# Context attention in pairs of heads, with the mask added by VectorE and both halves of the softmax normalised by ScalarE

## Chip, core and metric

One core of one Trainium2 chip. The time is the device time of one execution in microseconds, and the profile is of one execution of the whole program on that core. The engines are TensorE (PE; its weight loads are listed as PEld), VectorE (DVE), ScalarE (ACT), GpSimd (POOL) and SyncE (SP).

## What is computed

A two-layer transformer block on `x` of 4 x 256 x 256 and a context of 4 x 64 x 256, all float32. The program runs five parts one after the other: `layer0_attention`, `layer0_ffn`, `layer1_ctx_attention`, `layer1_attention`, `layer1_moe`. The change is in the third alone:

```python
q = rms_norm((x @ wq).reshape(B, L, 16, 128), q_norm_w)        # B = 4, L = 256
k = rms_norm((x @ wk).reshape(B, L, 4, 128), k_norm_w); v = (x @ wv).reshape(B, L, 4, 128)
k_ctx = rms_norm((h_ctx_kv @ wk_ctx)..., k_norm_w); v_ctx = (h_ctx_kv @ wv_ctx)...   # T = 64
q = q * cos + rotate_half(q) * sin; k = k * cos + rotate_half(k) * sin
scores = q @ concat([k_ctx, k]) / sqrt(128) + mask             # no mask on the context, causal on the rest
out = softmax(scores) @ concat([v_ctx, v]);  return out @ wo
```

Four query heads share one key and value head.

## The kernel before

`layer1_ctx_attention` (L731) has a program for each engine, written out by hand; semaphores tie them together, and every engine takes its instructions in the order written. The outer loop runs over N = 16 **groups** (a batch element and a key head), n = 0 to 15; the inner one over the four heads j of the group, one **slot** for each. Groups 1 to 14 are a hardware loop (`Fori`). Every float32 operand of a matmul is held as a high and a low float16 half, and each product takes three passes (`PASSES`): ScalarE copies the high half out of PSUM, VectorE then subtracts it for the low half.

What a head goes through, with the engine and the function:

- PE `q_project` (L823): 12 matmuls of 128 columns, two row tiles of one head. `q_rows` are two buffers in banks 0 and 4.
- ACT `q_squares` (L974): two squares of 128 columns with their sum; POOL `q_inv` (L1230) makes the root of it by a power. DVE `q_rope` (L1114): two products of 256 columns, out of PSUM; POOL `rope_sum` adds them.
- PE `q_turn`: two transposes. ACT `q_hi` and DVE `q_lo` (L1124): 256 columns each, into `qkT`.
- PE `score` (L846): row tile 0 has 192 columns (128 causal, 64 context), row tile 1 has 320; bank 2. A matmul of `ident_bf` by `causal_bf` puts the mask into each diagonal block first. Row tile 0 is two pieces in each pass, so 11 matmuls with the masks.
- DVE `row_max` (L1130): the negated maximum of the 192 and of the 320 columns out of PSUM (L1134), then `exp_bias` (L1138), the product of the two maxima with the two roots in `rq`.
- ACT `exponent` (L991): two exponentials out of PSUM bank 2 into `prob`, with `row_sum`.
- DVE `row_inv` (L1140): the reciprocal (L1145), then the 320 columns of `prob` times it (L1148). ACT `prob_norm` (L1001): the 192 columns.
- PE `prob_turn`: four transposes into bank 3. ACT `prob_hi`, DVE `prob_lo` (L1152): 512 columns.
- PE `attend` (L882): 12 matmuls. ACT `out_hi` (L1024), DVE `out_lo` (L1158, instruction L1161): 256 columns. PE `out_project`: 6 matmuls, gathered over the four heads.

In slot j the engines work on several heads at once. VectorE's order is written in its `slots` (L1164): `row_max(j+1)`, `prob_lo(j)`, `q_lo(j+2)`, in slot 2 also `k_lo` (the keys of the next group), `q_rope(j+3)`, `row_inv(j+1)`, `out_lo(j)`, then in slot 0 `k_rows` (five products for the keys) and in slot 1 `v_lo` (three subtractions for the values). ScalarE's (L1036): `prob_hi(j)`, `q_hi`, in slot 2 `k_hi`, `exponent(j+1)`, in slot 0 `q_hi` instead at this place and `k_squares`, in slot 1 `v_hi`, then `prob_norm(j+1)`, `out_hi(j)`, `q_squares`, `piece_hi`. TensorE's (L907): `score(j+1)`, `prob_turn(j)`, `kv_project` of the next group in slots 0 and 1, `q_turn(j+2)`, `out_project(j-1)`, `q_project` for the next group, `attend(j)`. GpSimd also splits the weights of the next part (`split_piece`, L1256) while the loop runs.

## Time and profile before

| | |
|---|---|
| runs | 855.28 us median of 3 (852.56 to 855.56) |
| the profiled execution | 853.88 us, its span 852.1 us (1.8 us lie around it) |
| part of the span in this loop | about 108 to 446 us: first score matmul to last `group_out` |
| busy over the whole span | PE 84%, DVE 85%, ACT 65%, POOL 63% |

Durations in the rows overlap on one engine, as the next instruction starts before the last has ended; what an instruction takes of its engine is read from start to start. "Idle before" is the time in which the engine had nothing running, with the instruction that ended it. Part 2 of the page, the span in 40 slices, shows the granted TensorE clock at 9 tenths or more in all slices of the loop.

### The profile page before, as it was taken

How to read it: one execution, taken by the hardware profiler on the slowest of the kernel's cores; microseconds unless marked ns; L12 is line 12 of the kernel's file. 1: busy time of each engine (PE TensorE's matmuls, PEld its weight loads, DVE VectorE, ACT ScalarE, POOL GpSimd, SP SyncE). 2: the span in 40 equal slices, each digit the busy share in tenths (PEclk: the TensorE clock that was granted, in tenths of full speed). 3: DMA queues.
4: the chain of work that ended last, by engine and by line, in shares of the span. 5: the costliest groups of instructions: out<-in, count | busy, mean ns of one | idle time of the engine just before them, and what ended most of it. 6: DMA issues, size and time to landing. Idle time of an engine off the chain costs nothing. (4 is left out here: it accounts for less than half of the span.)

```text
span 852.1 us, 26127 instructions
## 1 busy us (share of the span) xinstructions
PE 715.2 (84%) x7477; PEld 597.5 (70%) x7477; DVE 721.1 (85%) x1856; ACT 551.1 (65%) x1683; POOL 533.1 (63%) x660
## 2 busy tenths in 40 slices
PE   2244489999999999999965799999999999994777
PEld 1033477777777777777744688888888888883455
DVE  5988678888888888888867899999999999996687
ACT  4551367887888888778863466766666666664623
POOL 4641256777677777667753877777777777774232
PEclk9998699999999999999997999999999999998789
DMA  8300100000000000000004000000000000000000
GB/s 299 98 1 13 32 2 27 25 25 25 25 25 25 25 25 25 25 25 25 25 26 112 7 9 7 6 6 6 6 6 9 9 6 6 6 7 26 1 26 26
DMA packets 32270, 23.55 MB, mean 28 GB/s; under 512 B 6768, under 2 KB 30448, under 8 KB 31728
## 3 DMA queue, kind: packets, MB, share of 16 engines
q1 hardware_dynamic: 32240, 23.17, 9.4%
q8 instruction: 16, 0.26, 0.1%
q14 instruction: 14, 0.11, 0.0%
HBM read 22.11 MB, written 1.05 MB: 27 GB/s over the span
## 5 line engine op out<-in xcount | busy, mean ns | idle before, releaser
L1383 PE MATMUL ps<-w_fqkv,hT 128*128 (+1 forms) x768 | 141.7, 277 | 5.5 <-DVE vpair L1589 3.9
L1386 PE MATMUL ps<-w_fqkv,hT 128*128 (+1 forms) x768 | 136.3, 222 | 0.0
L1717 POOL TENSOR_TENSOR rope_a<-qk_raw,tab_cos 128x512 f32<-128x512 f32 x64 | 81.6, 1274 | 44.2 <-DVE qk_raw L1582 43.0
L1724 POOL TENSOR_TENSOR rope_a<-rope_a,rope_b 128x512 f32<-128x512 f32 x64 | 81.4, 1272 | 34.5 <-DVE rope_b L1599 34.5
L1383 PEld LDWEIGHTS ps<-w_fqkv,hT 128*128 (+1 forms) x768 | 76.0, 99 | 17.2 <-DVE vpair L1589 3.4
L997 ACT ACTIVATE prob<-ps,exp_bias,small 128x192 f32<-128x192 f32 (+1 forms) x128 | 71.2, 560 | 18.3 <-DVE exp_bias L1138 16.3
L1247 POOL TENSOR_TENSOR rope_b<-rope_b 128x256 f32<-128x256 f32 x64 | 46.6, 728 | 50.7 <-DVE rope_b L1122 50.7
L1386 PEld LDWEIGHTS ps<-w_fqkv,hT 128*128 (+1 forms) x768 | 76.0, 99 | 2.3
L888 PE MATMUL ps<-probT,vpair 128*128 128x128 f16 (+1 forms) x768 | 64.1, 233 | 11.6 <-DVE probT L1155 10.2
L888 PEld LDWEIGHTS ps<-probT,vpair 128*128 (+1 forms) x768 | 52.8, 98 | 20.2 <-DVE probT L1155 17.9
L1509 ACT ACTIVATE prob<-ps,neg_max 128x128 f32<-128x128 f32 (+1 forms) x128 | 52.7, 417 | 16.5 <-DVE neg_max L1614 15.5
L1501 ACT ACTIVATE qkT<-ps 128x512 f16<-128x512 f32 x64 | 38.2, 597 | 38.8 <-PE ps L1399 38.7
L861 PE MATMUL ps<-kT,qkT 128*128 (+2 forms) x576 | 63.3, 238 | 0.0
L1599 DVE TENSOR_TENSOR rope_b<-qk_raw,tab_sin 128x512 f32<-128x512 f32 x64 | 60.3, 942 | 0.0
L1582 DVE SCALAR_TENSOR_TENSOR qk_raw<-w_xkv,ps 128x512 f32<-128x512 f32 x64 | 43.7, 683 | 17.9 <-PE ps L1386 15.8
L830 PE MATMUL ps<-w_xq_moe,hT 128*128 (+1 forms) x768 | 55.2, 222 | 0.0
L901 PE MATMUL ps<-w_xo,oT 128*128 (+1 forms) x384 | 53.4, 274 | 2.0 <-DVE oT L1161 0.9
L1452 PE MATMUL ps<-w_fo,oT 128*128 (+1 forms) x384 | 52.4, 273 | 1.1 <-DVE oT L1638 1.1
L830 PEld LDWEIGHTS ps<-w_xq_moe,hT 128*128 (+1 forms) x768 | 48.8, 99 | 1.6
L1134 DVE TENSOR_REDUCE neg_max<-ps 128x1 f32<-128x192 f32 (+1 forms) x128 | 47.9, 416 | 1.8 <-PE ps L861 0.4
L1235 POOL TENSOR_TENSOR small<-small,neg_half 128x2 f32<-128x2 f32 x64 | 45.2, 707 | 5.0
L1161 DVE TENSOR_TENSOR oT<-ps,oT 128x256 f16<-128x256 f32 x64 | 27.2, 425 | 24.4 <-ACT oT L1028 24.4
(230 smaller groups left out, 2254.9 us busy)
## 6 DMA issues: line engine op xcount, KB each, us to landing
w_fo<-in_L_xattn_wq SPq DMA_DIRECT2D x2, 1024.0 KB, 10.7
w_fo<-in_L_xattn_wo SPq DMA_DIRECT2D x2, 1024.0 KB, 5.4
piece<-in_L_ffn_wq SPq DMA_DIRECT2D x16, 128.0 KB, 2.2
piece<-in_L_ffn_wk SPq DMA_DIRECT2D x16, 128.0 KB, 2.3
piece<-in_L_ffn_wv SPq DMA_DIRECT2D x16, 128.0 KB, 2.2
piece<-in_L_ffn_wo SPq DMA_DIRECT2D x16, 128.0 KB, 2.3
piece<-in_L_ffn_we SPq DMA_DIRECT2D x32, 64.0 KB, 1.8
x<-in_x SPq DMA_DIRECT2D x1, 1024.0 KB, 5.7
```

The lines of the kernel that those rows point to most:

```text
L830: last = nc.tensor.matmul(q_rows[j % 2][:, P * t:P * t + P], hT[:, a, c, bass.ds(b * S + t * P, P)], m.w_xq[:, w, c, bass.ds(h * HD, HD)], ...
L861: last = nc.tensor.matmul(bank(2, at, at + width), m.qkT[:, j % 2, a, P * t:P * t + P], m.kT[:, n % 2, w, k0:k0 + width], start=False, sto ...
L888: last = nc.tensor.matmul(ps_o[:, o0:o0 + w_], m.vpair[:, n % 2, a, t], m.probT[:, j % 2, w, p0:p0 + w_], start=(t == 2 and i == 0), stop= ...
L901: last = nc.tensor.matmul(bank(5, 256 * t, 256 * t + 256), m.oT[:, j % 2, a, P * t:P * t + P], m.w_xo[:, w, h], start=(j == 0 and i == 0 a ...
L997: nc.scalar.activation(m.prob[:, j % 2, a0:a1], bank(2, a0, a1), ACT.Exp, bias=m.exp_bias[:, j % 2, t:t + 1], scale=rq[:, j, t:t + 1], acc ...
L1383: nc.tensor.matmul(bank(j % 2, 256 * t, 256 * t + 256), rows, m.w_fqkv[:, w, c, 0:2, bass.ds(h * HD, HD)], start=(c == 0 and i == 0), stop ...
L1386: last = nc.tensor.matmul(bank(2, P * t, P * t + P), rows, m.w_fqkv[:, w, c, 2, bass.ds(h * HD, HD)], start=(c == 0 and i == 0), stop=(c = ...
L1452: last = nc.tensor.matmul(bank(6, 256 * t, 256 * t + 256), m.oT[:, j % 2, a, P * t:P * t + P], m.w_fo[:, w, h], start=(j == 0 and i == 0 a ...
L1509: nc.scalar.activation(m.prob[:, j % 2, a0:a1], bank(4, a0, a1), ACT.Exp, bias=m.neg_max[:, j % 2, t:t + 1], accum_out=m.row_sum[:, j % 2, ...
L1599: nc.vector.tensor_tensor(by_half(m.rope_b[:, j % 2]), by_half(qk_raw[j % 2])[:, :, ::-1, :], m.tab_sin[:].rearrange("p t k (a d) -> p (t ...
L1717: nc.gpsimd.tensor_tensor(m.rope_a[:, j % 2], qk_raw[j % 2], m.tab_cos[:].rearrange("p t k d -> p t (k d)"), ALU.mult).then_inc(s["ra"], 1)
L1724: nc.gpsimd.tensor_tensor(m.rope_a[:, j % 2], m.rope_a[:, j % 2], m.rope_b[:, j % 2], ALU.add).then_inc(s["rope"], 1)
```

## The change

The query side works on pairs of heads: `q_project` gives 512 columns (two row tiles of two heads) as 12 matmuls of 256 columns, in two halves that are called from different slots; squares, ropes, sums, transposes and halves are done once a pair. The squares are written out (512 columns) and VectorE sums them. `kT` holds the keys a second time (448 columns, `k_turn` has four transposes), so that the scores of row tile 0 are one piece of 192 columns: 6 matmuls a head, and no mask matmuls. VectorE adds the mask to the scores and takes the maximum in one instruction, which writes the masked scores into `prob`; the exponentials then read `prob` and not PSUM. ScalarE normalises both halves, 192 and 320 columns. The loop runs over groups 1 to 13, and group 14 stands written out behind it. GpSimd builds the mask once.

```diff
-    kT = sb("kT", [P, 2, 2, 320], F16)
+    mask = sb("mask", [P, 4 * P])
+    max_gate = sb("max_gate", [P, 1])
+    kT = sb("kT", [P, 2, 2, 448], F16)
...
+            def q_project(n, jp, t):
...
+                for c in range(C):
+                    for i, (a, w) in enumerate(PASSES):
+                        last = nc.tensor.matmul(q_rows[jp][:, 256 * t:256 * t + 256],
+                                                hT[:, a, c, bass.ds(b * S + t * P, P)],
+                                                m.w_xq[:, w, c, bass.ds(h * HD, 2 * HD)],
+                                                start=(c == 0 and i == 0), stop=(c == C - 1 and i == 2))
...
-                for t, diagonal, spans in ((0, 0, ((0, 64, 128), (128, 0, 64))), (1, 384, ((192, 0, 320),))):
-
-                    nc.tensor.matmul(bank(2, diagonal, diagonal + P), m.ident_bf[:], m.causal_bf[:],
-                                     start=True, stop=False, skip_group_check=True)
+                for t, (a0, a1) in enumerate(halves_of_scores):
...
+                        last = nc.tensor.matmul(bank(2, a0, a1), m.qkT[:, j // 2, a, q0:q0 + P],
+                                                m.kT[:, n % 2, w, P * t:P * t + a1 - a0], start=(i == 0), stop=(i == 2),
...
-                for t in range(2):
-                    last = nc.scalar.activation(junk[t], q_rows[j % 2][:, P * t:P * t + P], ACT.Square,
-                                                scale=MEAN_SQ, accum_out=rq[:, j, t:t + 1])
+                nc.scalar.activation(squares, q_rows[jp], ACT.Square, scale=MEAN_SQ).then_inc(s["sq"], 1)
...
-                    nc.scalar.activation(m.prob[:, j % 2, a0:a1], bank(2, a0, a1), ACT.Exp,
+                for t, (a0, a1) in enumerate(halves_of_scores):
+                    nc.scalar.activation(m.prob[:, j % 2, a0:a1], m.prob[:, j % 2, a0:a1], ACT.Exp,
...
-                nc.scalar.activation(m.prob[:, j % 2, 0:192], m.prob[:, j % 2, 0:192], ACT.Copy,
-                                     scale=m.inv_sum[:, j % 2, 0:1]).then_inc(s["norm0"], 1)
+                for t, (a0, a1) in enumerate(halves_of_scores):
+                    nc.scalar.activation(m.prob[:, j % 2, a0:a1], m.prob[:, j % 2, a0:a1], ACT.Copy,
+                                         scale=m.inv_sum[:, j % 2, t:t + 1]).then_inc(s["norm"], 1)
...
+                nc.vector.tensor_tensor(qa[jp], rows, tabq_cos, ALU.mult).then_inc(s["ra"], 1)
+                nc.vector.tensor_tensor(halves(qb), swap_halves(rows), halves(tabq_sin), ALU.mult).then_inc(s["rb"], 1)
+                done(dve, s["exp"], 4 * kp - 4)
+                sums = rq[:, 2 * jp:2 * jp + 2].rearrange("p h t -> p t h")
+                nc.vector.tensor_reduce(sums, squares.rearrange("p (t h d) -> p t h d", t=2, h=2), AX.X,
+                                        ALU.add).then_inc(s["sqs"], 1)
...
+                done(dve, s["pT"], k - 1)
+                nc.vector.memset(m.max_gate[:], 0.0)
+                for t, (a0, a1) in enumerate(halves_of_scores):
+                    nc.vector.tensor_tensor_reduce(m.prob[:, j % 2, a0:a1], bank(2, a0, a1), m.mask[:, a0:a1], 1.0, -3e38,
+                                                   ALU.add, ALU.max,
+                                                   m.neg_max[:, j % 2, t:t + 1]).then_inc(s["max"], 1)
                 dve.wait_ge(s["max"], 2 * k + 2)
-                dve.wait_ge(s["rq"], k + 1)
-                nc.vector.tensor_tensor(m.exp_bias[:, j % 2], m.neg_max[:, j % 2], rq[:, j], ALU.mult).then_inc(s["bias"], 1)
+                dve.wait_ge(s["rq"], 2 * n + j // 2 + 1)
+                nc.vector.scalar_tensor_tensor(out=m.exp_bias[:, j % 2], in0=m.neg_max[:, j % 2], scalar=-1.0,
+                                               in1=rq[:, j], op0=ALU.mult, op1=ALU.mult).then_inc(s["bias"], 1)
...
-                dve.wait_ge(s["inv"], k + 1)
-                nc.vector.tensor_scalar(m.prob[:, j % 2, 192:512], m.prob[:, j % 2, 192:512],
-                                        m.inv_sum[:, j % 2, 1:2], None, ALU.mult, ALU.add,
-                                        accum_out=m.norm_sum[:, j % 2, 0:1]).then_inc(s["norm1"], 1)
...
-                    if not (last and j >= 1):
-                        q_rope(n + (j + 3) // 4, (j + 3) % 4)
+                    if j % 2 and not last:
+                        q_rope(n + 1, j // 2)
```

In VectorE's `slots`, `q_lo` of a pair now stands in slots 0 and 2, `q_rope` of a pair in slots 1 and 3; in ScalarE's, `q_hi` in slots 0 (behind the exponentials) and 2, `q_squares` in slots 0 and 2. In TensorE's, `q_turn` stands in slots 0 and 2, and each slot has one half of a pair's `q_project`.

VectorE, slot 1 in the loop, from the bias of the exponentials to the end of the slot's part on the output. Before:

```order
L1138 TENSOR_TENSOR exp_bias<-neg_max,small 128x2
L1155 TENSOR_TENSOR probT<-ps,probT 128x512
L1127 TENSOR_TENSOR qkT<-ps,qkT 128x256
L1118 ISA
L75 REGISTER_ALU
L1121 TENSOR_TENSOR rope_b<-ps,tab_cos 128x256
L1122 TENSOR_TENSOR rope_b<-ps,tab_sin 128x256
L1145 RECIPROCAL inv_sum<-row_sum 128x2
L1148 TENSOR_SCALAR prob,norm_sum<-prob,inv_sum 128x320
L1161 TENSOR_TENSOR oT<-ps,oT 128x256
```

And with the change, from the maximum on (L1143 is the add with its maximum, two rows for each half):

```order
L1141 MEMSET max_gate 128x1
L1143 ISA prob,neg_max<-ps,mask 128x192
L1143 ISA neg_max 128x1
L1143 ISA prob,neg_max<-ps,mask 128x320
L1143 ISA neg_max 128x1
...
L1148 SCALAR_TENSOR_TENSOR exp_bias<-neg_max,small 128x2
L1160 TENSOR_TENSOR probT<-ps,probT 128x512
...
L1123 TENSOR_TENSOR rope_b<-ps,tab_cos 128x512
L1124 TENSOR_TENSOR qk_raw<-ps,tab_sin 128x512
...
L1127 TENSOR_REDUCE small<-xn 128x2x2
...
L1155 RECIPROCAL inv_sum<-row_sum 128x2
L1166 TENSOR_TENSOR oT<-ps,oT 128x256
```

Nothing stands any more between the reciprocal and the output's low half; the ropes are of 512 columns, with a sum behind them.

ScalarE, the end of the same slot. Before:

```order
L966 ACTIVATE vpair<-ps 128x256
L1005 ACTIVATE prob<-prob,inv_sum 128x192
L1028 ACTIVATE oT<-ps 128x256
```

With the change:

```order
L976 ACTIVATE vpair<-ps 128x256
L1011 ACTIVATE prob<-prob,inv_sum 128x192
L1011 ACTIVATE prob<-prob,inv_sum 128x320
L1034 ACTIVATE oT<-ps 128x256
```

The second normalisation has come between the first one and the output's high half; this is so in all four slots.

## Rows read from the trace of the kernel before

**Rows 1.** Timeline of ScalarE, `k_hi` of groups 2 and 15 (start us, us, ..., [idle before]).

```profile
146.47 0.44 ACT L972 ACTIVATE kT<-ps 128x320 f32 x1 [0.71 <-PE ps L819]
...
420.49 0.44 ACT L972 ACTIVATE kT<-ps 128x320 f32 x1 [0.69 <-PE ps L819]
```

**Rows 2.** Windows, one group: PE, PEld, DVE, ACT, POOL busy, granted clock, DMA.

```profile
293.85:314.90 21.05, 20.04 (x231) 16.68 (x228) 17.83 (x54) 16.83 (x63) 14.71 (x25) 1.00 0.09 25
```

**Rows 3.** Timeline of VectorE, slot 3 of that group, then pieces of slots 0 and 1.

```profile
297.56 0.75 DVE L1134 TENSOR_REDUCE neg_max<-ps 128x1 f32<-128x192 f32 x2
298.34 0.54 DVE L1138 TENSOR_TENSOR exp_bias<-neg_max,small 128x2 f32<-128x2 f32 x1
298.80 0.68 DVE L1155 TENSOR_TENSOR probT<-ps,probT 128x512 f16<-128x512 f32 x1
299.40 0.41 DVE L1127 TENSOR_TENSOR qkT<-ps,qkT 128x256 f16<-128x256 f32 x1
299.74 0.41 DVE L1121 TENSOR_TENSOR rope_b<-ps,tab_cos 128x256 f32<-128x256 f32 x1
...
300.40 0.15 DVE L1145 RECIPROCAL inv_sum<-row_sum 128x2 f32<-128x2 f32 x1
300.58 0.55 DVE L1148 TENSOR_SCALAR_CACHE_REDUCE prob<-prob,inv_sum 128x320 f32<-128x320 f32 x1
301.05 0.08 DVE L1148 DVE_READ_ACCUMULATOR prob<-prob,inv_sum 128x1 f32 x1
301.34 0.42 DVE L1161 TENSOR_TENSOR oT<-ps,oT 128x256 f16<-128x256 f32 x1 [0.20 <-ACT oT L1028]
301.87 0.76 DVE L1134 TENSOR_REDUCE neg_max<-ps 128x1 f32<-128x192 f32 x2
...
304.89 0.42 DVE L1127 TENSOR_TENSOR qkT<-ps,qkT 128x256 f16<-128x256 f32 x1 [1.28 <-ACT qkT L989]
...
307.57 0.86 DVE L1100 SCALAR_TENSOR_TENSOR xn<-ps,small,rope_a 128x128 f32<-128x128 f32 x3
...
308.86 0.75 DVE L1134 TENSOR_REDUCE neg_max<-ps 128x1 f32<-128x192 f32 x2
...
313.22 0.61 DVE L1087 SCALAR_TENSOR_TENSOR vpair<-ps,vpair 64x128 f32 x2
...
314.20 0.74 DVE L1134 TENSOR_REDUCE neg_max<-ps 128x1 f32<-128x192 f32 x2
```

**Rows 4.** Timeline of ScalarE, slot 3 of the same group.

```profile
298.92 0.51 ACT L997 ACTIVATE prob<-ps,exp_bias,small 128x192 f32<-128x192 f32 x1
...
299.42 0.61 ACT L997 ACTIVATE prob<-ps,exp_bias,small 128x320 f32<-128x320 f32 x1
299.92 0.20 ACT L997 ACTIVATION_READ_ACCUMULATOR prob<-ps,exp_bias,small 128x1 f32 x1
300.58 0.46 ACT L1005 ACTIVATE prob<-prob,inv_sum 128x192 f32<-128x192 f32 x1 [0.46 <-DVE inv_sum L1145]
300.94 0.36 ACT L1028 ACTIVATE oT<-ps 128x256 f16<-128x256 f32 x1
```

**Rows 5.** Groups by line, shapes apart: xcount, busy us, mean ns, idle before.

```profile
L1034 ACT ACTIVATE qk_raw<-ps 128x512 f32<-128x512 f32 x16 | 9.6, 598 | 1.1 <-PE ps L901 1.1
L1517 ACT ACTIVATE prob<-prob,inv_sum 128x128 f32<-128x128 f32 x64 | 25.8, 402 | 18.1 <-DVE inv_sum L1622 16.4
L1509 ACT ACTIVATE prob<-ps,neg_max 128x128 f32<-128x128 f32 x64 | 23.5, 368 | 16.5 <-DVE neg_max L1614 15.5
L665 DVE TENSOR_REDUCE small<-w_fqkv 128x1 f32<-128x512 f32 x4 | 2.5, 676 | 0.0
```

**Rows 6.** The line of the bias of the exponentials: shortest, median, longest, in ns.

```profile
L1138 DVE TENSOR_TENSOR exp_bias<-neg_max,small x64: 160/453/674, 110.7 to 438.8; 128x2 f32<-128x2 f32 x64
```

**Rows 7.** Timeline of TensorE, slots 2 and 3 of the same group.

```profile
295.02 1.00 PE L888 MATMUL ps<-probT,vpair 128*128 128x256 f16 x12 [0.43 <-DVE probT L1155]
...
297.95 0.82 PE L901 MATMUL ps<-w_xo,oT 128*128 x6
298.60 0.83 PE L830 MATMUL ps<-w_xq_moe,hT 128*128 x12
```

More of the change, by code:

```diff
@@ L275, in _build @@
     m.ln_turn = ln_turn
+    m.mask = mask
+    m.max_gate = max_gate
     m.meanvar = meanvar
@@ L817, in k_turn @@
                 pe.wait_ge(s["vlo"], 3 * n + 3)
[L818 to L819 removed]
+                for t, at in ((0, 128), (1, 64), (1, 256), (2, 384)):
+                    last = nc.tensor.transpose(bank(6, at, at + P), k_a[:, t], m.ident)
                 last.then_inc(s["kT"], 1)
[L822 to L834 removed]
@@ L836, in q_turn @@
-            def q_turn(n, j):
-                k = 4 * n + j
-                pe.wait_ge(s["rope"], k + 1)
-                done(pe, s["qhi"], k)
-                done(pe, s["qlo"], k)
-                for t in range(2):
-                    last = nc.tensor.transpose(bank(1, P * t, P * t + P), qa[j % 2][:, t], m.ident)
+            def q_project(n, jp, t):
+                b, h = n // G, (n % G) * G + 2 * jp
+                kp = 2 * n + jp
+                if t == 0:
+                    done(pe, s["ra"], kp - 1)
+                    done(pe, s["rb"], kp - 1)
+                for c in range(C):
[4 more added lines that the diff above has]
+                                                start=(c == 0 and i == 0), stop=(c == C - 1 and i == 2))
+                if t == 1:
+                    last.then_inc(s["q"], 1)
@@ L843, in q_turn @@
+            def q_turn(n, jp):
+                kp = 2 * n + jp
+                pe.wait_ge(s["rope"], kp + 1)
+                done(pe, s["qhi"], kp)
+                done(pe, s["qlo"], kp)
+                for hp in range(2):
+                    for t in range(2):
+                        at = 256 * hp + P * t
+                        last = nc.tensor.transpose(bank(1, at, at + P), qa[jp][:, 2 * t + hp], m.ident)
                 last.then_inc(s["qT"], 1)
@@ L954, in k_squares @@
                 for t in range(3):
-                    last = nc.scalar.activation(junk[2 + t], ps_kv[:, t], ACT.Square, scale=MEAN_SQ,
+                    last = nc.scalar.activation(junk[t], ps_kv[:, t], ACT.Square, scale=MEAN_SQ,
                                                 accum_out=rk[:, t:t + 1])
@@ L1038, in slots @@
                     prob_hi(n, j)
-                    if j != 0 and not (last and j >= 2):
-                        q_hi(n + (j + 2) // 4, (j + 2) % 4)
                     if j == 2 and not last:
+                        q_hi(n + 1, 0)
                         k_hi(n + 1)
@@ L1053, in slots @@
                     out_hi(n, j)
-                    if not last:
-                        q_squares(n + 1, j)
+                    if j % 2 == 0 and not last:
+                        q_squares(n + 1, j // 2)
                     if j == 0 and not first:
@@ L1208, in _ @@
             k_lo(0)
[L1209 to L1210 removed]
+            dve.wait_ge(s_mask, 3)
             row_max(0, 0)
@@ L1289, in _ @@
             m.ln_rstd(pool, ln, tiles)
+            nc.gpsimd.memset(m.mask[:], 0.0).then_inc(s_mask, 1)
+            pool.wait_ge(s_mask, 1)
+            nc.gpsimd.tensor_copy(m.mask[:, 0:128], m.cst("causal")).then_inc(s_mask, 1)
+            nc.gpsimd.tensor_copy(m.mask[:, 384:512], m.cst("causal")).then_inc(s_mask, 1)
             nc.gpsimd.memset(eps, 1e-6).then_inc(s_pre, 1)
```

202 lines of the change are left out of this document (88 added, 114 removed).

## The prediction

> **What bounds the kernel now.** I first looked for the length of one group. `k_hi` runs once a group; from group 2 to group 15 it starts 273.94 us and 13 groups later [rows 1], so a group takes 21.07 us and the loop, some 15.5 such groups, most of the stretch from 108 to 446 us. What a group gains or loses counts about 15 times.
>
> Next the busy time in one group [rows 2]: PE 20.04 of 21.05 us, DVE 17.83, ACT 16.83, POOL 14.71, at full granted clock. That looks like a kernel bound by TensorE. But PE's busy time counts matmuls that stand in the pipeline: twelve matmuls of 128 columns cover 0.83 us [rows 7], the last of them 0.22 us long, so they follow each other every 0.055 us and take 0.66 us. And PE waits in front of `attend` for VectorE's `prob_lo`, 0.43 us in slot 2 [rows 7]. The next view is therefore VectorE's timeline, read from start to start [rows 3]. In slot 3 it goes: the two maxima 0.78, bias 0.46, `prob_lo` 0.60, `q_lo` 0.34, two ropes 0.66, reciprocal 0.18, the normalisation of 320 columns with a wait of 0.20 behind it 0.76, `out_lo` with the wait for the next scores 0.53. Sum 4.31 us, the distance of the two maxima. Four such slots are 17.24; slot 0 has besides a wait of 1.28 us in front of `q_lo` and `k_rows` (1.29 from start to start), slot 1 has `v_lo` (0.98), slot 2 `k_lo`, some 0.40 as an instruction of 320 columns. Together 21.2 us, against 21.07 measured. So the group is as long as **VectorE's list with its few waits**; PE fits into it. What matters is what the change does to that list, and to what VectorE waits for inside it.
>
> The important wait is the one in front of `out_lo`. It needs ScalarE's `out_hi`, which is written behind `prob_norm`, which needs the reciprocal. In slot 3 ScalarE starts the 192 columns at 300.58 and `out_hi` 0.36 later, which ends 0.36 after that [rows 4]. VectorE normalises its 320 columns in that time, and only 0.20 us are left as a wait [rows 3].
>
> **The change, part by part, for one group.**
>
> *The common part of a slot.* (a) The memset of one column has no row that fits; I bound it by nothing and by the 0.15 us of the reciprocal of two columns [rows 3], and take 0.07, the middle. (b) The add with its maximum reads PSUM and a mask. Nearest is the maximum alone, 0.75 us for both in a row [rows 3]: the second begins 0.27 after the first and takes 0.48. A reading of the sum behind it is 0.08 [rows 3]. I take 0.27 + 0.48 + 0.08 + 0.03 for the hand-over = 0.86, against 0.78. The other bound is an instruction with an accumulated result, 0.55 for 320 columns against 0.48 [rows 3]: 0.07 more for each half, 0.13 a slot. I take the low one, as the long one also reads a scale by partition. (c) The bias has the same two small operands in SBUF as before: 0.16 at best, median 0.45 [rows 6]. It is long where GpSimd is busy, and GpSimd gets less to do here, so I take 0.40 and keep 0.16 and 0.60 for the range. (d) `prob_lo` stays 0.60, (e) the reciprocal 0.18. (f) Now ScalarE normalises both halves before `out_hi`. The 192 columns give way after 0.36 [rows 4]; from 0.40 for 128 columns [rows 5] and 0.46 for 192 [rows 4], 320 take 0.56 and give way after 0.46. Together 0.82. (g) `out_hi` 0.37 and 0.03 for the hand-over, (h) `out_lo` 0.34. Sum 0.07 + 0.86 + 0.40 + 0.60 + 0.18 + 0.82 + 0.40 + 0.34 = **3.67 us**. In (f) and (g) VectorE now stands still, about 1.2 us in each slot: its own 320 columns, which covered this time, are gone, and it has nothing else written there. Four slots: 14.68.
>
> *What lies between `prob_lo` and the reciprocal.* A rope of 512 columns out of PSUM costs what `prob_lo` costs, 0.60 from start to start. The sum over the 512 squares is like L665, 0.68 for 512 [rows 5], so also 0.60. Slots 1 and 3: 3 x 0.60 = 1.80 each, 3.60. In slot 2 `q_lo` 0.60 and `k_lo` with 448 columns 0.53: 1.13. In slot 0 `q_lo` waits as before: the exponentials take 1.20 from start to the last reading [rows 4], `q_hi` with 512 columns 0.60 (L1034) [rows 5] comes behind them, `prob_lo` covers about 0.55 of it, so a wait of some 1.25 and then 0.60: 1.85. `k_rows` and `v_lo` stay, 2.27. These sum to 8.85.
>
> *Period:* 14.68 + 8.85 = **23.5 us** against 21.07, +2.45 a group. Where did VectorE's savings go? It loses 4 x 0.55 of normalising, but the time is waited for all the same, and longer by the second ScalarE instruction; half the calls of ropes and halves save their fixed 0.08 only, and the squares' sum adds 1.20 a group.
>
> *The exponentials* now read SBUF. L1517 (SBUF, a scale by partition, 128 columns) takes 0.40 and L1509 (PSUM, an exponential with a bias by partition) 0.37 [rows 5], so I add 0.03 each. They stand on VectorE's path only in slot 0 (0.06); where there are no ropes they are covered by 1.13 of work and about meet it. *TensorE*: 20 matmuls of scores and 24 of the projection go, one transpose comes. The projection keeps its columns: six matmuls of 256 columns start 0.65 us before the next group of instructions, and twelve of 128 take 0.66 [rows 7], so widening gives nothing. The scores lose 256 columns, 0.11 us a slot by the same rate. All of it lies beside VectorE's list, value 0. In case the cover is wrong it is the second rival. *ScalarE*: four normalisations of 0.46 come, eight small squares become two of 0.50 and four `q_hi` two longer ones. It ends near where it was, under 18 us of the longer group. *GpSimd*: ropes and powers twice instead of four times, each longer; less in all and hidden. The *buffers* change no wait: bank 2 is free after the maxima and no longer after the exponentials, but nobody waited for it in the slots I read.
>
> *Outside the period.* 15 groups x 2.45 = 36.8. In the last group, without ropes, the slot is closed by the exponentials: from the bias's end 1.24 for them, then (e) to (h) and (a) to (c) again, 4.4 us a slot, where before a slot without the ropes was about 0.7 shorter than slot 3: 3 x 0.8 = 2.4. Ahead of the loop two ropes and a sum (1.80) are done twice before the first maximum, instead of three pairs of 0.66 with a `q_lo` more: +1.5. The mask on GpSimd is made while it waits for the first keys. Sum +40.7. From the profiled execution's 853.9 that gives 894.6; the median of the runs is 1.4 above that execution, so I say **896 us**.
>
> **Range.** Low: bias always at 0.16 (-0.96 a group), memset free (-0.28), second normalisation 0.05 cheaper (-0.20): -1.44 x 15 = -22, 874. High: the longer add-maximum (+0.52), memset 0.15 (+0.32), bias 0.60 (+0.80): +1.64 x 15 = +25, 921. The rivals stretch it to 870 to 928.
>
> **Rivals.**
> 1. *The add-maximum runs at half rate*, or in two passes. No row shows this instruction at all; two operands and two results speak for it, against it that L1155, also with PSUM and SBUF as sources, runs at the rate of the maximum [rows 3]. The bare 512 columns are 2 x 0.27 (the difference of 512 and 256 columns in rows 3 is 0.27) = 0.53 a slot, 2.1 a group, 32 us: 928.
> 2. *TensorE was the bound after all*, its 95% [rows 2] meaning what it says. Then 4 x 0.11 for the columns go, and with them stalls of issue that 44 fewer matmuls avoid: some 0.5 a group. 15 x 0.95 = 14: 840. It decides if VectorE's idle time ahead of `out_lo` stays at 0.2 and the group is as long as PE's own list. The Trainium skill ("TensorE: Matmul & The Clock Gate", Back-to-back issue gap) puts the spacing in a real kernel at about 81 ns for 128 columns and 131 ns for 512. By that rule, estimated, 24 matmuls of some 98 ns for 48 of 81 would save 1.5 us a group more and this rival would give 817. Here the twelve of 128 columns are 55 ns apart [rows 7], so this trace doesn't follow it.
> 3. *Even*: the wait ahead of `out_lo` is there, but the bias is short and ropes overlap better than I think, so that all of it sums to nothing: 855. Even my low bound has +1.0 a group, so this needs two errors.
>
> **Chances.** The forecast with its range 0.82, rival 1 0.09, rival 2 0.06, rival 3 0.03. A measurement of this kernel tells about 0.5%, 4.3 us, from no change. So faster 0.06, same 0.03, slower 0.91.
>
> **What the changed profile would show.** `k_hi` every 23.5 us, PE's busy time down to some 17 to 18 of it with waits for `prob` ahead of `prob_turn`. VectorE idle 1.1 to 1.3 us ahead of `out_lo`, released by ScalarE's `out_hi`, in all four slots: this is the step on which all rests. Ropes and the sum of squares at about 0.68 each, L1143 at 0.35 and 0.48 with a short reading each, the second normalisation at 0.56. Granted clock still full in the loop, the two later parts as long as before. Wrong it would be if the idle time ahead of `out_lo` is under half a microsecond, if L1143 takes twice its maximum's time, or if a group is under 21 us.

## The result, and the profile after

The changed kernel takes 899.89 us (median of 4, 895.61 to 900.34), the kernel before 855.02 in the same rounds: ratio 1.0516, 95% interval 1.0482 to 1.055. The change costs 45 us. The profiled execution is the shortest of the four, 895.61 us with a span of 893.8, that is 41.7 us more than that of before; the other three lie 4 to 5 us above it.

The page's first lines (span; busy time of each engine):

```profile
span 893.8 us, 24053 instructions
PE 709.1 (79%) x6789; PEld 575.9 (64%) x6789; DVE 702.7 (79%) x1859; ACT 566.1 (63%) x1491; POOL 512.4 (57%) x567
```

PE and DVE now have 79% each, where they had 84 and 85%. Only ScalarE has more to do than before (551.1 us on the page of before, now 566.1); the two fuller engines have less, and wait more. `k_hi` of groups 2 and 15 in ScalarE's timeline, the same places as in [rows 1]:

```profile
151.34 0.54 ACT L982 ACTIVATE kT<-ps 128x448 f32 x1 [0.80 <-PE ps L825]
...
459.83 0.54 ACT L982 ACTIVATE kT<-ps 128x448 f32 x1 [0.78 <-PE ps L825]
```

That is 308.49 us for 13 groups, **23.73 us a group** against 21.07. The last `k_hi` is 39.3 us later than before, of the 41.7. One group as a window, against [rows 2]:

```profile
294.01:317.75 23.74, 19.49 (x186) 15.30 (x185) 16.62 (x54) 17.79 (x51) 13.36 (x19) 1.00 0.08 22
```

DVE's busy time fell by 1.2 us while the group became 2.7 us longer. VectorE's timeline for slot 3 shows how, beside [rows 3], and then the marks of slots 0 and 1:

```profile
297.76 0.35 DVE L1143 CUSTOM_DVE_ANT_0 prob<-ps,mask 128x192 f32<-128x192 f32 x1
297.78 0.06 DVE L1141 MEMSET max_gate<- 128x1 f32 x1
298.03 0.08 DVE L1143 DVE_READ_ACCUMULATOR2_ANT neg_max<- 128x1 f32 x1
298.03 0.48 DVE L1143 CUSTOM_DVE_ANT_0 prob<-ps,mask 128x320 f32<-128x320 f32 x1
...
298.56 0.56 DVE L1148 SCALAR_TENSOR_TENSOR exp_bias<-neg_max,small 128x2 f32<-128x2 f32 x1
299.05 0.68 DVE L1160 TENSOR_TENSOR probT<-ps,probT 128x512 f16<-128x512 f32 x1
299.65 0.67 DVE L1123 TENSOR_TENSOR rope_b<-ps,tab_cos 128x512 f32<-128x512 f32 x1
300.24 0.68 DVE L1124 TENSOR_TENSOR qk_raw<-ps,tab_sin 128x512 f32<-128x512 f32 x1
300.84 0.67 DVE L1127 TENSOR_REDUCE small<-xn 128x4 f32<-128x512 f32 x1
301.44 0.15 DVE L1155 RECIPROCAL inv_sum<-row_sum 128x2 f32<-128x2 f32 x1
302.83 0.42 DVE L1166 TENSOR_TENSOR oT<-ps,oT 128x256 f16<-128x256 f32 x1 [1.24 <-ACT oT L1034]
...
303.49 0.36 DVE L1143 CUSTOM_DVE_ANT_0 prob<-ps,mask 128x192 f32<-128x192 f32 x1
...
306.82 0.69 DVE L1133 TENSOR_TENSOR qkT<-ps,qkT 128x512 f16<-128x512 f32 x1 [1.66 <-ACT qkT L995]
...
310.46 0.35 DVE L1143 CUSTOM_DVE_ANT_0 prob<-ps,mask 128x192 f32<-128x192 f32 x1
...
316.78 0.35 DVE L1143 CUSTOM_DVE_ANT_0 prob<-ps,mask 128x192 f32<-128x192 f32 x1
```

Read from maximum to maximum, slot 3 is 5.73 us (4.31 before), slot 0 6.97 and slot 1 6.32. After the reciprocal nothing runs for 1.24 us. ScalarE's and TensorE's timelines of the same stretch say what is done in that time:

```profile
301.62 0.91 ACT L1011 ACTIVATE prob<-prob,inv_sum 128x192 f32<-128x192 f32 x2 [1.10 <-DVE inv_sum L1155]
302.43 0.36 ACT L1034 ACTIVATE oT<-ps 128x256 f16<-128x256 f32 x1
```

```profile
302.58 0.66 PE L881 MATMUL ps<-const,prob 128*128 128x128 f32 x4 [1.14 <-ACT prob L1011]
...
312.03 0.82 PE L837 MATMUL ps<-w_xq_moe,hT 128*128 x6
312.69 0.99 PE L893 MATMUL ps<-probT,vpair 128*128 128x256 f16 x12
```

ScalarE stood idle for 1.10 us before the reciprocal, normalises both halves in 0.81 from start to start, then makes `out_hi`; VectorE waits for that, and PE waits 1.14 for the same normalisation. The three engines work one after another where before two of them worked at once. Over the whole loop, the groups by line (xcount, busy us, mean ns, idle before):

```profile
L1166 DVE TENSOR_TENSOR oT<-ps,oT 128x256 f16<-128x256 f32 x64 | 27.2, 425 | 79.7 <-ACT oT L1034 79.7
L1143 DVE CUSTOM_DVE_ANT_0 prob<-ps,mask 128x320 f32<-128x320 f32 x64 | 31.1, 486 | 0.0
L1143 DVE CUSTOM_DVE_ANT_0 prob<-ps,mask 128x192 f32<-128x192 f32 x64 | 22.6, 354 | 0.0
L1011 ACT ACTIVATE prob<-prob,inv_sum 128x320 f32<-128x320 f32 x64 | 34.9, 546 | 0.0
```

The wait ahead of `out_lo` is 79.7 us for 64 slots, 1.25 each: it is there in every slot. The add with its maximum takes 0.354 and 0.486 us; its second instruction starts 0.27 us after the first, as that of the bare maximum did, and the short reading runs beside it.

### The profile page after: what moved, and what is told of

The parts are those of the page before. It is cut to its first block and busy times, and to the rows that moved or that the text cites. A ratio compares the mean times of both kernels' runs of the same rounds, so it can differ in the third digit from the quotient of the medians.

```text
span 893.8 us, 24053 instructions
## 1 busy us (share of the span) xinstructions
PE 709.1 (79%) x6789; PEld 575.9 (64%) x6789; DVE 702.7 (79%) x1859; ACT 566.1 (63%) x1491; POOL 512.4 (57%) x567
## 3 DMA queue, kind: packets, MB, share of 16 engines
HBM read 22.11 MB, written 1.05 MB: 26 GB/s over the span
## 5 line engine op out<-in xcount | busy, mean ns | idle before, releaser
L1002 ACT ACTIVATE prob<-prob,exp_bias,small 128x192 f32<-128x192 f32 (+1 forms) x128 | 75.7, 592 | 40.6 <-DVE exp_bias L1148 40.6
L1166 DVE TENSOR_TENSOR oT<-ps,oT 128x256 f16<-128x256 f32 x64 | 27.2, 425 | 79.7 <-ACT oT L1034 79.7
L1011 ACT ACTIVATE prob<-prob,inv_sum 128x192 f32<-128x192 f32 (+1 forms) x128 | 58.0, 500 | 30.9 <-DVE inv_sum L1155 30.0
L1255 POOL TENSOR_TENSOR rope_b<-rope_b,qk_raw 128x512 f32<-128x512 f32 x32 | 40.4, 1264 | 59.4 <-DVE qk_raw L1124 59.4
L881 PE MATMUL ps<-const,prob 128*128 128x128 f32 x256 | 40.6, 281 | 32.8 <-ACT prob L1011 32.7
L868 PE MATMUL ps<-kT,qkT 128*128 (+2 forms) x384 | 54.1, 277 | 11.9 <-DVE kT L1113 10.0
L1281 POOL TENSOR_TENSOR w_fqkv<-xn,w_fqkv 128x256 f32 (+1 forms) x48 | 32.2, 670 | 47.9 <-ACT w_fqkv L1028 43.9
L881 PEld LDWEIGHTS ps<-const,prob 128*128 128x128 f32 x256 | 28.5, 141 | 46.6 <-ACT prob L1011 45.3
```

The costliest lines, as they stand in the source:

```text
L868: last = nc.tensor.matmul(bank(2, a0, a1), m.qkT[:, j // 2, a, q0:q0 + P], m.kT[:, n % 2, w, P * t:P * t + a1 - a0], start=(i == 0), stop= ...
L881: last = nc.tensor.transpose(ps_pT[:, at:at + P], pr[:, src:src + P], m.ident)
L1002: nc.scalar.activation(m.prob[:, j % 2, a0:a1], m.prob[:, j % 2, a0:a1], ACT.Exp, bias=m.exp_bias[:, j % 2, t:t + 1], scale=rq[:, j, t:t + 1],
L1011: nc.scalar.activation(m.prob[:, j % 2, a0:a1], m.prob[:, j % 2, a0:a1], ACT.Copy, scale=m.inv_sum[:, j % 2, t:t + 1]).then_inc(s["norm"], 1)
```

## The experiments

Each time stands beside the kernel before in the same rounds; ratios have 95% intervals. A number of us that an experiment gives back is the difference of two medians, the changed kernel's being 899.89. Periods are mean distances of `k_hi` within the loop, groups 2 to 14; by this measure the changed kernel has 23.78 (its median group, used below, is 23.77) and the kernel before 21.08.

**1. VectorE normalises the 320 columns again**, the rest as changed.

```diff
-                for t, (a0, a1) in enumerate(halves_of_scores):
-                    nc.scalar.activation(m.prob[:, j % 2, a0:a1], ..., scale=m.inv_sum[:, j % 2, t:t + 1])...
+                nc.scalar.activation(m.prob[:, j % 2, 0:192], ..., scale=m.inv_sum[:, j % 2, 0:1])...
...
+                nc.vector.tensor_scalar(m.prob[:, j % 2, 192:512], ..., m.inv_sum[:, j % 2, 1:2], None, ALU.mult,
+                                        ALU.add, accum_out=m.norm_sum[:, j % 2, 0:1])...
```

> The changed kernel, with VectorE normalising the 320 columns of a head again and ScalarE only the 192. My theory (VectorE stands still 1.24 us ahead of out_lo in each slot, because both normalisations now stand on ScalarE ahead of out_hi): the 0.55 us instruction comes back into that time and the wait behind it falls to about 0.2, so reciprocal to out_lo is 0.76 again and not 1.39; 4 x 0.63 = 2.5 us off a group of 23.7, about 21.2, and the kernel at about 862 us. Rival (moving the normalisation is neutral, the pairs and the sum of squares cost the time): a group of 23 or more, 890 us or more.

873.21 us, 1.0238 (1.0189 to 1.0287): 26.7 us back, period 22.1. VectorE's timeline, slot 2:

```profile
305.76 0.55 DVE L1158 TENSOR_SCALAR_CACHE_REDUCE prob<-prob,inv_sum 128x320 f32<-128x320 f32 x1
...
306.52 0.42 DVE L1171 TENSOR_TENSOR oT<-ps,oT 128x256 f16<-128x256 f32 x1 [0.20 <-ACT oT L1034]
307.18 0.06 DVE L1141 MEMSET max_gate<- 128x1 f32 x1 [0.24 <-PE ps L868]
```

The idle time fell to 0.20 in three slots and to 0.48 in slot 0, as the theory has it, and this part of the change is the largest. The size was expected larger, 2.5 us a group against some 1.65. The expectation set 1.39 against 0.76, but 0.76 counts from the normalisation: with the reciprocal it is 0.94 (300.40 to 301.34 in [rows 3]), so a slot could give back 0.45 and four slots 1.8. Of this the 0.48 of slot 0 takes 0.28, and once a group VectorE now meets a wait of 0.24 for the scores behind `out_lo`. The bias became shorter at the same time (rows under experiment 4), which gives some 0.4 back.

**2. `out_hi` ahead of the normalisations.** If the serial stretch is only a matter of ScalarE's order, this should undo it.

```diff
+                    out_hi(n, j)
                     if not (last and j == 3):
                         prob_norm(n + (j + 1) // 4, (j + 1) % 4)
-                    out_hi(n, j)
```

> The changed kernel, with ScalarE's out_hi written ahead of prob_norm in all slots. My theory: VectorE's wait ahead of out_lo goes from 1.24 to near 0; the normalisations then only delay prob_turn, prob_hi and prob_lo, of which VectorE's next maximum and bias cover most. A group of 20 to 21.5 us, 845 to 865 us. In slot 0 out_hi has to wait for an attend that comes late behind kv_project and holds the normalisations up, so some wait is left there. Rival (the chain exponentials, reciprocal, normalisations, transposes, prob_hi, prob_lo is itself as long as the slot, so the wait only moves to prob_lo): a group of 23 or more, 888 us or more.

896.83 us, 1.0484 (1.0459 to 1.0509): 3 us back, hardly clear of the noise, where 35 to 55 were expected. In the groups by line, stretch 150 to 420 us, of this kernel:

```profile
L1163 DVE TENSOR_TENSOR probT<-ps,probT 128x512 f16<-128x512 f32 x45 | 30.8, 685 | 15.4 <-ACT probT L1018 15.4
L1169 DVE TENSOR_TENSOR oT<-ps,oT 128x256 f16<-128x256 f32 x46 | 19.3, 420 | 24.0 <-ACT oT L1034 23.8
L1136 DVE TENSOR_TENSOR qkT<-ps,qkT 128x512 f16<-128x512 f32 x23 | 15.7, 683 | 27.1 <-ACT qkT L995 27.1
L1158 DVE RECIPROCAL inv_sum<-row_sum 128x2 f32<-128x2 f32 x45 | 7.0, 157 | 5.5 <-ACT prob L1002 5.5
```

and the same view and stretch of the changed kernel:

```profile
L1166 DVE TENSOR_TENSOR oT<-ps,oT 128x256 f16<-128x256 f32 x45 | 19.1, 425 | 55.8 <-ACT oT L1034 55.8
L1133 DVE TENSOR_TENSOR qkT<-ps,qkT 128x512 f16<-128x512 f32 x23 | 15.7, 683 | 18.4 <-ACT qkT L995 18.4
```

The wait for `out_hi` falls by 32 us, but 30 come back at three other places: the later normalisation makes `prob_turn`, `prob_hi` and so `prob_lo` late. A part of this is not the order but TensorE's clock. Windows of three groups in a row of this kernel (the granted clock is the number behind the five engines):

```profile
248.27:272.74 24.47, 20.67 (x186) 16.30 (x185) 16.65 (x54) 17.84 (x52) 13.40 (x19) 0.93 0.08 21
272.74:296.93 24.19, 20.40 (x186) 16.27 (x185) 16.65 (x54) 17.85 (x51) 13.40 (x19) 0.93 0.08 22
296.93:319.98 23.05, 19.12 (x186) 15.36 (x185) 16.65 (x54) 17.85 (x51) 13.40 (x19) 1.00 0.08 23
```

So it goes on through the loop: two groups of three hold a fall of the clock and are 1.1 to 1.5 us longer, the third has the full clock and takes 23.05, 0.72 less than a group of the changed kernel. By the groups at full clock the new order would be worth some 11 us in 15 groups (an estimate), not 3. That is still far from 35 to 55, and in a group at full clock the other waits of VectorE give back most of what `out_hi` no longer costs: 6.04 us of waits in all against 6.82. So the rival stated for this run holds, with a smaller loss: turning round two links of the chain moves most of the wait. PE waits for one of them, VectorE for the other.

**3. The same part alone, on the kernel before:** ScalarE normalises both halves there.

```diff
-                nc.scalar.activation(m.prob[:, j % 2, 0:192], ..., scale=m.inv_sum[:, j % 2, 0:1]).then_inc(s["norm0"], 1)
+                for t, (a0, a1) in enumerate(((0, 192), (192, 512))):
+                    nc.scalar.activation(m.prob[:, j % 2, a0:a1], ..., scale=m.inv_sum[:, j % 2, t:t + 1])...
...
-                dve.wait_ge(s["inv"], k + 1)
-                nc.vector.tensor_scalar(m.prob[:, j % 2, 192:512], ..., accum_out=m.norm_sum[:, j % 2, 0:1])...
```

> The kernel before, with the one part alone that ScalarE normalises both halves. My theory: reciprocal to out_lo grows from 0.76 to 1.39 us in slot 3 and by nearly as much in the others, in slots 0 and 1 a little less since 0.5 to 0.6 of wait was there already: +1.8 to +2.5 us a group, 882 to 893 us. Rival (VectorE saves 0.55 and the wait is covered): 855 us, within half a per cent of the kernel before.

868.6 us, 1.0148 (1.0118 to 1.0178), period 21.86: 13 us and not 27 to 38. The wait ahead of `out_lo` did become 1.24 us. Two things are missing. The expectation made the same slip as that of experiment 1: 0.45 a slot, 1.8 us a group, was to be expected. The rest is in the row of the bias (shortest, median, longest):

```profile
L1139 DVE TENSOR_TENSOR exp_bias<-neg_max,small x64: 160/161/495, 110.5 to 451.4; 128x2 f32<-128x2 f32 x64
```

Its median fell from 453 ns [rows 6] to 161 and its mean from 428 to 226, so 0.2 us a slot and 12.9 us in all 64, since it seldom falls on an instruction of GpSimd any more (14 of the 64 take over 0.2 us, 58 before). So the part costs 13 us on one kernel and 27 on the other, and both figures hold a change of the bias: without it they would be some 26 and 21 us (an estimate, with the 6.0 us that the bias lost in experiment 1). What a part costs depends on what the shift does to an instruction that it doesn't touch.

**4. ScalarE sums the squares** in four instructions of 128 columns a pair, VectorE's sum is gone.

```diff
-                nc.scalar.activation(squares, q_rows[jp], ACT.Square, scale=MEAN_SQ).then_inc(s["sq"], 1)
+                for i in range(4):
+                    last = nc.scalar.activation(squares[:, P * i:P * i + P], q_rows[jp][:, P * i:P * i + P], ACT.Square,
+                                                scale=MEAN_SQ, accum_out=rq[:, 2 * jp + i % 2, i // 2:i // 2 + 1])
...
-                nc.vector.tensor_reduce(sums, squares.rearrange(...), AX.X, ALU.add).then_inc(s["sqs"], 1)
```

> The changed kernel, with ScalarE summing the squares in four instructions of 128 columns for a pair, and VectorE's sum of 512 columns gone. My theory: VectorE's list loses 0.60 in slots 1 and 3, 1.2 us a group, and ScalarE's 1.0 us more lies in slots 0 and 2 behind out_hi, where it waits for nothing that VectorE needs soon: 881 us. Rival (ScalarE's extra instructions delay prob_hi and with it prob_lo): 895 to 905 us.

885.63 us, 1.036 (1.0336 to 1.0384): 14.3 us back, period 22.74, which is 1.0 less. Not all of this is the sums. The bias, over the whole loop, of the changed kernel, of experiment 1 and of this one:

```profile
L1148 DVE SCALAR_TENSOR_TENSOR exp_bias<-neg_max,small 128x2 f32<-128x2 f32 x64 | 25.7, 402 | 3.6
L1148 DVE SCALAR_TENSOR_TENSOR exp_bias<-neg_max,small 128x2 f32<-128x2 f32 x64 | 19.7, 308 | 3.6
L1149 DVE SCALAR_TENSOR_TENSOR exp_bias<-neg_max,small 128x2 f32<-128x2 f32 x64 | 18.8, 294 | 3.6
```

It became 6.9 us shorter, 0.4 a group. So of the 1.20 that the two sums take of VectorE about 0.6 counts; the rest returns as a wait for `prob_hi`, 6.1 us ahead of `prob_lo` between 150 and 420 us, 0.5 a group.

**5. The mask by a matmul again**, with the bare maximum, and exponentials out of PSUM.

```diff
+                    nc.tensor.matmul(bank(2, diagonal, diagonal + P), m.ident_bf[:], m.causal_bf[:],
+                                     start=True, stop=False, skip_group_check=True)
...
-                    nc.vector.tensor_tensor_reduce(m.prob[...], bank(2, a0, a1), m.mask[:, a0:a1], 1.0, -3e38, ALU.add, ALU.max, ...)
+                    nc.vector.tensor_reduce(m.neg_max[:, j % 2, t:t + 1], bank(2, a0, a1), AX.X, ALU.max)...
...
-                    nc.scalar.activation(m.prob[:, j % 2, a0:a1], m.prob[:, j % 2, a0:a1], ACT.Exp,
+                    nc.scalar.activation(m.prob[:, j % 2, a0:a1], bank(2, a0, a1), ACT.Exp,
```

> The changed kernel, with the mask put in by TensorE's two matmuls of 128 columns again, the maximum alone on VectorE and the exponentials out of PSUM. My theory: the add with its maximum takes 0.80 us from the first to the bias where the maximum alone takes 0.78, and TensorE has room; so within 5 us of 900, at most some us faster by the exponentials (0.03 each) in slot 0. Rival (the new instruction or the exponentials out of SBUF cost the time): 885 us or less.

897.41 us, 1.05 (1.0477 to 1.0523), period 23.76 against 23.77. The exchange as a whole is neutral: rival 1 has nothing left, and the two matmuls and the PSUM source cost nothing that shows in the sum.

**6. In slot 0 the second pair's `q_turn` and `q_hi` early**, against the 1.66 us ahead of `q_lo`.

```diff
+                    if j == 0:
+                        q_turn(n, 1)
                     prob_turn(n, j)
                     if j == 0 and left >= 1:
                         kv_project(n + 1, 0)
-                    if j == 0:
-                        q_turn(n, 1)
...
+                    if j == 0:
+                        q_hi(n, 1)
                     if not (last and j == 3):
                         exponent(n + (j + 1) // 4, (j + 1) % 4)
-                    if j == 0:
-                        q_hi(n, 1)
```

> The changed kernel, with the transposes of the second pair written ahead of prob_turn and kv_project on TensorE in slot 0, and ScalarE's q_hi of that pair ahead of the exponentials. My theory: of the 1.66 us that VectorE waits ahead of q_lo in slot 0, the turn late behind kv_project and the place of q_hi behind the exponentials are the cause; the exponentials begin 0.5 us later and are then waited for some 0.5 us by the reciprocal. -1.0 to -1.2 us a group, 882 to 886 us. Rival (slot 0 is held by TensorE's own list of 6.1 us with kv_project, or by the normalisations): less than 0.4 us a group, 895 us or more.

893.25 us, 1.0466 (1.0439 to 1.0492), period 23.6: 7 us of the 14 to 18 expected by the medians, and 3 by the spans of the profiled executions (890.6 against 893.8). The wait for `q_hi` is gone and appears further down in the same slot of VectorE's timeline:

```profile
305.29 0.17 DVE L1155 RECIPROCAL inv_sum<-row_sum 128x2 f32<-128x2 f32 x1 [0.36 <-ACT prob L1002]
...
307.74 0.42 DVE L1166 TENSOR_TENSOR oT<-ps,oT 128x256 f16<-128x256 f32 x1 [2.28 <-ACT oT L1034]
```

The exponentials are late now, and with them the reciprocal, the normalisation and `out_hi`. My theory named the wait as the loss; it was only where the loss showed.

**7. Experiments 1 and 4 together:** what is left of the change are the pairs of heads and the mask.

> The changed kernel with two parts undone: VectorE normalises the 320 columns and ScalarE sums the squares. What stays is the pairs of heads, the 192 and 320 columns and the mask on VectorE. By what the two parts gave alone (26.7 and 14.3 us) it is 859 us; my theory allows 856 to 866, no faster than the kernel before, since the pairs save VectorE only 0.08 for each call that is gone and slot 0 still waits for q_hi. Rival (pairs and fewer matmuls were a gain hidden under the two losses): under 850 us.

867.7 us, 1.0155 (1.0133 to 1.0177), period 21.7. The parts don't add up: 26.7 + 14.3 = 41.0 alone, 32.2 together. Of the missing 8.8 us some 5.5 are the bias, which each part alone had shortened (by 6.0 and 6.9 us of busy time) and which both together shorten only once (by 7.4, to 18.3). And the pairs and the mask alone still cost 0.6 us a group. VectorE's waits in the groups by line, stretch 150 to 410 us, of this kernel

```profile
L1172 DVE TENSOR_TENSOR oT<-ps,oT 128x256 f16<-128x256 f32 x48 | 20.4, 425 | 17.6 <-ACT oT L1039 17.6
L1134 DVE TENSOR_TENSOR qkT<-ps,qkT 128x512 f16<-128x512 f32 x25 | 17.1, 682 | 21.9 <-ACT qkT L1001 21.9
L1142 DVE MEMSET max_gate<- 128x1 f32 x48 | 2.8, 59 | 5.4 <-PE ps L868 3.0 <-PE ps L882 2.4
```

and of the kernel before:

```profile
L1161 DVE TENSOR_TENSOR oT<-ps,oT 128x256 f16<-128x256 f32 x50 | 21.2, 425 | 18.4 <-ACT oT L1028 18.4
L1127 DVE TENSOR_TENSOR qkT<-ps,qkT 128x256 f16<-128x256 f32 x49 | 20.2, 412 | 15.5 <-ACT qkT L989 15.5
```

44.9 us of waits against 33.9 in some 12 groups: 0.9 us a group more, for a `q_hi` of 512 columns (0.60) where one of 256 came before, for the scores, and for the transposes of `prob` (L882), which the new maximum has to wait for as it writes into `prob`. A pair saves the fixed part of an instruction and pays with the wait for the larger piece.

**8. The bias by two instructions with a scalar by partition**, on the kernel before. In place of one product of two small tensors:

```diff
-                nc.vector.tensor_tensor(m.exp_bias[:, j % 2], m.neg_max[:, j % 2], rq[:, j], ALU.mult)...
+                for t in range(2):
+                    last = nc.vector.tensor_scalar(m.exp_bias[:, j % 2, t:t + 1], m.neg_max[:, j % 2, t:t + 1],
+                                                   rq[:, j, t:t + 1], None, ALU.mult)
```

> The kernel before, with the bias of the exponentials made by two instructions of one column with a scale by partition, instead of one with two operands in SBUF. My theory: that one instruction takes 0.16 us where GpSimd stands still and up to 0.67 where it works, since both read SBUF; one tensor operand does not wait for GpSimd, so two take 0.30 together, always. VectorE's list is the bound, so 0.1 to 0.15 a slot less, 5 to 9 us in all: 846 to 850 us. Rival (the long ones are no matter of the operands, or each instruction of one column waits as well): 855 us or more.

**848.45 us**, 0.9931 (0.991 to 0.9951), period 20.64. It is the fastest kernel of the study and beats both. The line of the bias:

```profile
L1139 DVE TENSOR_SCALAR exp_bias<-neg_max,small x128: 200/208/216, 110.2 to 433.4; 128x1 f32<-128x1 f32 x128
```

All 128 instructions take 0.20 to 0.22 us, also where GpSimd works; the two of a slot take 0.33 together, where the one instruction had a mean of 0.43.

**9. The same, and the early turn of experiment 6** for the third head.

```diff
+                    if j == 0:
+                        q_turn(n, 2)
                     prob_turn(n, j)
...
-                    if j != 0 and not (last and j >= 2):
+                    if not (last and j >= 2):
                         q_hi(n + (j + 2) // 4, (j + 2) % 4)
...
-                    if j == 0:
-                        q_hi(n, 2)
```

> The kernel before with the bias by two scalar instructions, and in slot 0 the turn of the third head ahead of prob_turn and its q_hi ahead of the exponentials. If slot 0's wait of 1.28 us ahead of q_lo were only the order, it would be 1 us a group less than with the bias alone: 833 to 837 us. By what the same move gave in the changed kernel (the wait came back ahead of out_lo, as attend stands behind kv_project on TensorE) I take 0.3 to 0.5 a group: 841 to 845 us. Rival: all of it comes back, 847 to 850 us.

852.15 us, 0.9969 (0.9957 to 0.9982), 4 us slower than experiment 8. The wait ahead of `q_lo` (16.7 us between 150 and 410 us in experiment 8) is gone, and the one ahead of `out_lo` grows from 19.3 to 35.9. The expectation (841 to 845) missed for the reason of experiment 6, and the time lies above even its rival's 847 to 850.

**10. The scalar bias on the changed kernel.**

```diff
-                nc.vector.scalar_tensor_tensor(out=m.exp_bias[:, j % 2], in0=m.neg_max[:, j % 2], scalar=-1.0, ...)
+                for t in range(2):
+                    last = nc.vector.tensor_scalar(m.exp_bias[:, j % 2, t:t + 1], m.neg_max[:, j % 2, t:t + 1],
+                                                   rq[:, j, t:t + 1], -1.0, ALU.mult, ALU.mult)
```

> The changed kernel with only the bias made by two scalar instructions. The bias has a median of 0.44 us there, two scalars take about 0.30; VectorE waits for the same chain afterwards, so all of it counts: 0.6 a group, 9 us, 889 to 893 us. Rival (it is on no path there): 898 to 901 us.

899.11 us, 1.0522 (1.0498 to 1.0547): nothing gained, and the time agrees with the expectation's other case, but for another reason. `k_hi` in ScalarE's timeline, three groups in a row:

```profile
392.09 0.55 ACT L982 ACTIVATE kT<-ps 128x448 f32 x1 [0.78 <-PE ps L825]
...
415.36 0.55 ACT L982 ACTIVATE kT<-ps 128x448 f32 x1 [0.78 <-PE ps L825]
...
439.86 0.54 ACT L982 ACTIVATE kT<-ps 128x448 f32 x1 [0.78 <-PE ps L825]
```

One group is 23.27 us, 0.50 less than changed, as the theory has it. The next is 24.50, and so on in turn. Windows of the longer one (the clock is the number behind the five engines):

```profile
415.36:425.00 9.64, 7.56 (x68) 5.40 (x66) 6.92 (x24) 7.51 (x20) 5.31 (x8) 1.00 0.00 0
426.40:429.50 3.10, 3.10 (x17) 2.44 (x17) 0.76 (x2) 2.45 (x11) 0.37 (x2) 0.53 0.55 150
429.50:439.86 10.36, 8.93 (x94) 7.45 (x92) 7.45 (x29) 7.29 (x20) 6.80 (x9) 1.00 0.02 6
```

For 3.1 us TensorE has a granted clock of 0.53, about its level of 1.2 GHz, and the transposes and matmuls of that stretch take 1.09, 1.49 and 1.20 us for 0.63, 0.82 and 0.82. This costs 1.2 us every second group and takes the gain back. PE was busy 7.56 of the 9.64 us before. In the profiled execution of the changed kernel every window from one `k_hi` to the next has 1.00 from the second `k_hi` on.

**11. Scalar bias, early turn, and `out_hi` first in slots 1 to 3**, all on the changed kernel. Beside the diffs of experiments 6 and 10:

```diff
+                    if j in (1, 2, 3):
+                        out_hi(n, j)
                     if not (last and j == 3):
                         prob_norm(n + (j + 1) // 4, (j + 1) % 4)
-                    out_hi(n, j)
+                    if j not in (1, 2, 3):
+                        out_hi(n, j)
```

> The changed kernel with the scalar bias, the early turn in slot 0, and out_hi ahead of the normalisations in slots 1, 2 and 3. If the order was the trouble, the three together give 882 us and less. If the second normalisation has lengthened the chain reciprocal, normalisations, transposes, prob_hi, prob_lo, attend itself, moving out_hi gives no more than in slot 2 or 3 some tenths: 880 to 886 us. Clearly under 870 would speak for the order, 880 and more for the chain.

878.52 us, 1.0276 (1.0252 to 1.03), period 22.39, the clock full in the loop. It lies between the two cases. Singly the three edits gave about 1, 7 and (in all four slots) 3 us, together 21. This looks as if each freed the way for the others, but two of the single ones were held back by the fall of the clock. By groups at full clock they are 0.50 (experiment 10), 0.2 (experiment 6) and 0.72 us (experiment 2) shorter than 23.77, in sum 1.4, and together 1.38: they add up. Still 17.6 us stand ahead of `prob_lo`, 26.0 ahead of `out_lo` and 11.1 ahead of the reciprocal between 150 and 410 us. So the better order and the scalar bias recover half of the 45 us. Against the kernel before with the same bias (experiment 8) the distance is still 30 us, and these waits are where it shows.

**12. Experiment 7 with the early turn and the scalar bias.**

> The kernel of the pairs and the mask (VectorE normalises, ScalarE sums the squares), with the early turn and the scalar bias. It was 867.7 us; the bias there has a mean of 0.28 us, so scalars give nothing; the early turn some 6 us. 860 to 864 us, so that the pairs by themselves still cost against the kernel before. Rival (the pairs gain once their wait in slot 0 is gone): under 850 us.

872.24 us, 1.0218 (1.0191 to 1.0246), slower than experiment 7, period 22.16. A miss, for a small part since the two scalar instructions take 0.33 where the bias of experiment 7 has a mean of 0.29: 32 us of waits ahead of `out_lo` between 150 and 420 us, and 8 ahead of `prob_lo`. The best version with pairs is that of experiment 7, 1.55% above the kernel before.

## Why the prediction was right

It said 896 us, in a range of 870 to 928, and the median is 899.89. Step by step:

- **VectorE's list with its few waits bounds the group:** held. Experiment 1 takes waits out of that list, 4 and 8 shorten instructions, and the kernel becomes faster. (The distance in [rows 1] is 274.02 us and not 273.94, so a group of before took 21.08; nothing hangs on it.) It is not the whole truth, as experiments 2, 6 and 9 show: the waits in the list are the ends of a chain through ScalarE and TensorE, and they move but don't vanish when its order is changed.
- **Period 23.5 us:** 23.73. The wait ahead of `out_lo` (about 1.2, in all slots) is 1.25, the normalisations, ropes and sums are within 0.03. Of the slots, 2 was forecast at 4.80 and is 4.73, 3 at 5.47 and is 5.73, 0 at 6.81 and is 6.97, 1 at 6.45 and is 6.32. Misses of both signs partly cancel in the sum.
- **The terms off:** the wait ahead of `q_lo` in slot 0 was put at 1.25 and is 1.66. `q_hi` does not only come behind the exponentials, it waits 0.32 more for PE's `q_turn`, which stands behind the projection of the next keys. The add with its maximum was put at 0.86 and takes 0.80 up to the bias, as the short readings run beside it. And "the buffers change no wait" missed: in slot 3 the new maximum has to wait 0.20 for PE's transposes (L881), as it writes into `prob`:

```profile
303.45 0.06 DVE L1141 MEMSET max_gate<- 128x1 f32 x1 [0.20 <-PE ps L881]
```

- **The bias** was taken as 0.40, and its mean is 0.402 (rows under experiment 4), against 0.428 before. The reason given, less work on GpSimd, was not tested; by experiments 1, 3 and 4 the size depends on where the instruction falls, so that this term came out right by luck as much as by reason.
- **The memset** takes 0.06 and starts beside the maximum: some 0.03 and not 0.07.
- **Outside the period** +1.5 was forecast ahead of the first maximum; it comes at 110.86 instead of 109.92, 0.9 later. From there to the last `out_lo` (444.61 before, 485.72 now) the kernel is 40.2 us longer, where 36.8 for the groups and 2.4 for the last one were forecast. The split was not met: the three slots up to the last `out_lo` take 11.76 us against 11.63 before, hardly more, and the groups, some 2.7 us longer each and not 2.45, make up for it. Behind the last `out_lo` 0.6 us are left, which nothing forecast.
- **PE's busy time** was to fall to 17 to 18 us a group and is 19.49. Work did go and the waits for `prob` are there, but busy time counts what stands in the pipeline; six matmuls of 256 columns follow each other in 0.66 us (312.03 to 312.69 above) and show as 0.82. I had warned of this reading myself, and then used it.
- **Rival 1** fell with the 0.354 and 0.486 us of L1143 and experiment 5. **Rival 2** fell: 44 matmuls fewer, and the group is longer. The Trainium skill's spacing of matmuls ("TensorE: Matmul & The Clock Gate", Back-to-back issue gap), on which its lower time rested, isn't seen here either: 0.66 us for six is 110 ns for 256 columns, twice the 55 ns for 128 [rows 7], so that the wider matmuls save nothing. **Rival 3** needed a short bias and better overlap; even experiment 11 is 23 us from even.

The 1.4 us between profiled execution and median were 4.3 for the changed kernel. The single executions have no trace, so what lengthened them isn't known. A fall of the clock in some groups, as in experiment 10, gets no support from their mean granted clocks: 0.930, 0.972 and 0.935 in the three longer ones, 0.935 in the profiled one.

Not tried: the negated maximum of the kernel before held in PSUM, as the place I had for it lies in a bank that TensorE writes meanwhile.

## What to carry to other kernels

Balancing busy time moves work off the fullest engine, but what counts is whether that engine then has something to do: VectorE's normalisation ran beside ScalarE's and behind nothing, and on ScalarE it came into a chain that VectorE and TensorE both waited for. Before an order is changed to remove a wait, follow what the moved instruction delays: the edits of experiments 2, 6, 9 and 12 gave back at other waits most or all of what they saved. Before the gains of single edits are added, or found not to add, look at what else moved with each: here the length of the bias (experiments 1, 3, 4 and 7) and TensorE's clock (experiments 2 and 10). Small instructions with two operands in SBUF deserve a look at their spread: shortest against median showed 0.3 us a slot (the rewriting gained 0.1), and the rewriting with a scalar by partition was the only gain over the kernel before.
